# Adjacency, x1 and degree tiles of a four-layer graph network: a copy from one batch's tiles to another's replaced by two sets that take turns

## The chip, the cores and the metric

The kernel runs on one core of one Trainium2 chip. The metric is the time of one launch on the device in microseconds (us), lower is better.

## The reference

128 graphs of 128 nodes with 128 features each go through four stages, and every stage is followed by a residual sum and a LayerNorm. The first is a hyperbolic graph layer, the second a gated graph network with five layers (GRU), the third a degree-normalised graph convolution, the fourth a graph convolution with a LayerNorm ahead and a ReLU.

```python
x = _layernorm(x + _L0_gnn_ref(x, adj))
x = _layernorm(x + _L1_gnn_ref(x, adj, nodemask, weight, w_ih, w_hh, b_ih, b_hh))
x = _layernorm(x + _L2_gnn_ref(x, adj, W, b))
x = _layernorm(x + _L3_gnn_ref(x, adj, W_rel, b_rel, W_root, ln_gamma, ln_beta))
# L0: project(expmap0(adj @ logmap0(x)))
# L1: A = (adj != 0); five times: m = h @ weight[l]; agg = A.T @ m; h = GRU(agg, h); then h * mask
# L2: d = adj.sum(-1) - diag(adj); (d**-0.5 * adj * d**-0.5) @ (x @ W.T + b)
# L3: h = LN(x); x + relu((adj @ h) @ W_rel + b_rel + h @ W_root)
```

The adjacency, the node features after stage 0 (called x1) and the degrees d are thus wanted twice: by stage 0 and the start of stage 1 (the "pre" work), and again by stages 2 and 3 (the "post" work). All inputs and the output are float32.

## The kernel before, in words

The graphs are taken in batches of BG = 16, so NB = 8 batches; a batch is G = 4 groups of C = 4 graphs, and a tile of a group is 128 partitions by 4 x 128. The GRU of a batch takes S = 20 slots, one for each pair of a layer and a group: slot t works on layer t // 4 and group t % 4. Each engine's program is written out by hand as `for b in range(-1, NB + 2): for t in range(S): slot(b, t)` (L355 to L359), everything unrolled. Into the slots of batch b the pre work of batch b+1 and the post work of batch b-1 are laid; at which slot each step of them falls is set by the constants PRE_*, POST_* (L45 to L91) and, for the first and last batch, HEAD_* and TAIL_*. `due` (L314) turns a constant into the pairs of batch and group that a slot has to serve; group g falls one slot after group g-1. `ge` (L306) is a wait on a semaphore, left out when the value is zero or less.

What one slot of the GRU does: TensorE sums messages into p_agg (L1029), ScalarE and VectorE split that into float16 high and low parts (L638, L835), TensorE makes the gates (L1011 to L1015), ScalarE applies the nonlinearities (L631, L679, L704), VectorE and GpSimd combine them (L831, L495, L841, L845), ScalarE and GpSimd split the new state (L684, L577), and SyncE issues a DMA transpose of the pair, hs_st to n_st (L431), which the TensorE sum of the next layer reads. SyncE carries all other transfers too: loads of x and adj (L401, L405), the first transposes (L445), the output (L468), and the moves that the change is about.

Those moves exist because the pre work of batch b+1 writes while the post work of batch b still reads. In the kernel before there is one tile each of adjT_pre, x1_pre and deg_pre (degree and its power -0.5, dinv_pre), which pre work writes, and one of adjT_post, x1_post, deg_post and mask_post, which post work reads:

- In slot 5 SyncE copies 16 columns of maskT to mask_post (L437) and, group by group, x1_pre to x1_post (L441). In slots 8 to 11 (ADJ_MOVE) it copies adjT_pre to adjT_post, one group a slot (L463), after waiting for the last reader of the group, conv_ps, and its writer, adjT_ready.
- In slot 8 (DEG_MOVE) VectorE copies both halves of deg_pre, 128 x 32 elements, to deg_post (L925), after four waits.
- Readers of the copies: TensorE at L1066 and L1096 (adjT_post, slots 8 to 11 and 2 to 5 of the next batch), VectorE at L886 (x1_post and mask_post, slots 18, 19, 0, 1), L901 and L931 (degree_post, slots 3 to 6), GpSimd at L533 and L539 (dinv_post, slots 0 to 3).
- Writers that wait for a copy to be done: ScalarE at L624 for x1_pre (slots 16 to 19, waits for x1_post_in) and at L696 for adjT_pre (slots 10 to 13, waits for adjT_post_in), VectorE at L826 and GpSimd at L583 for the degrees (slots 10 to 13 and 13 to 16, wait for deg_moved).

In slot 8 ScalarE also loads the table for Ln (L641), and the table for the gates again at L679.

## Time and profile before

| | us |
|---|---|
| median of 3 runs | 1060.96 (1059.24 to 1061.06) |
| the profiled execution, its own time | 1059.56 |
| its span, first to last instruction | 1057.8 |
| TensorE / VectorE / ScalarE / GpSimd busy | 963.2 / 858.2 / 877.5 / 787.0 |
| mean granted clock of TensorE | 0.979 |

The span is what all views of the trace cover; the time of the execution is 1.8 us more. Busy time counts an engine's instructions only, with waits and DMA issues left out. An idle stretch is put down to whatever released the waiting instruction last. PE is TensorE's matmuls, PEld its weight loads, DVE is VectorE, ACT ScalarE, POOL GpSimd and SPq the queue of SyncE. The trace names the tiles x1_pre and x1_post "x_pre" and "x_post", since it leaves numbers out.

### The profile page before, as it was taken

How to read it: one execution, taken by the hardware profiler on the slowest of the kernel's cores; microseconds unless marked ns; L12 is line 12 of the kernel's file. 1: busy time of each engine (PE TensorE's matmuls, PEld its weight loads, DVE VectorE, ACT ScalarE, POOL GpSimd, SP SyncE). 2: the span in 40 equal slices, each digit the busy share in tenths (PEclk: the TensorE clock that was granted, in tenths of full speed). 3: DMA queues.
4: the chain of work that ended last, by engine and by line, in shares of the span. 5: the costliest groups of instructions: out<-in, count | busy, mean ns of one | idle time of the engine just before them, and what ended most of it. 6: DMA issues, size and time to landing. Idle time of an engine off the chain costs nothing.

```text
span 1057.8 us, 20798 instructions
## 1 busy us (share of the span) xinstructions
PE 963.2 (91%) x6252; PEld 604.3 (57%) x6252; DVE 858.2 (81%) x2742; ACT 877.5 (83%) x1994; POOL 787.0 (74%) x1070
## 2 busy tenths in 40 slices
PE   5498989999999989999899999999899998999955
PEld 3344645675556645576556755566455754666455
DVE  4657698888987898978988889878989789868665
ACT  7687989878998789788998789987898889976643
POOL 4755888778795897868886897958978688865472
PEclk9699999999999999999999999999999999999978
DMA  5244352324623454324523335234533332233201
GB/s 122 43 110 108 79 123 51 81 69 102 121 45 87 90 114 87 81 56 105 128 44 81 88 84 119 55 77 97 123 71 82 71 90 51 51 83 98 60 1 41
DMA packets 233534, 86.43 MB, mean 82 GB/s; under 512 B 173904, under 2 KB 225232, under 8 KB 233424
## 3 DMA queue, kind: packets, MB, share of 16 engines
q1 hardware_dynamic: 231968, 84.38, 35.8%
q8 instruction: 52, 0.85, 0.3%
q10 hardware_dynamic: 1456, 0.72, 0.3%
q14 instruction: 58, 0.48, 0.1%
HBM read 17.90 MB, written 8.39 MB: 25 GB/s over the span
## 4 chain that ended last, share of the span: by engine, by line
PE 39%; DVE 22%; POOL 19%; ACT 9%; issue 9%; DMA 1%; DVEq 0%; POOLq 0%; SPq 0%; ACTq 0%
POOL hs_st L577 5%; POOL d_s L495 5%; DVE h_st L845 3%; DVE p_z L841 3%; DVE res L901 3%; PE p_b L1065 3%; PE p_b L1066 3%; PE p_agg L1029 3%; PE p_a L1087 3%; DVE st L778 3%; POOL deg_pre L583 3%; PE p_n L1011 3%; POOL ball L565 2%; PE p_r L1015 2%; PE p_r L1012 2%
## 5 line engine op out<-in xcount | busy, mean ns | idle before, releaser
L577 POOL TENSOR_TENSOR hs_st<-h_st,hs_st 128x512 f16<-128x512 f32 x128 | 149.4, 1168 | 162.8 <-ACT hs_st L684 162.8
L831 DVE SCALAR_TENSOR_TENSOR p_n<-p_n,bias_hn,r_s 128x512 f32<-128x512 f32 x160 | 120.9, 756 | 119.4 <-ACT r_s L631 119.3
L495 POOL TENSOR_TENSOR d_s<-h_st,c_s 128x512 f32<-128x512 f32 x128 | 162.7, 1271 | 31.1 <-ACT c_s L704 31.0
L631 ACT ACTIVATE r_s<-p_r,bias_rz,down 128x512 f32<-128x512 f32 x160 | 125.0, 781 | 6.4 <-PE p_r L1015 6.3
L679 ACT ACTIVATE p_z<-p_z,bias_rz,down 128x512 f32<-128x512 f32 x160 | 119.8, 749 | 10.3 <-PE p_z L1015 9.0
L704 ACT ACTIVATE c_s<-p_n,bi,down 128x512 f32<-128x512 f32 x160 | 124.0, 775 | 0.3 <-PE p_n L1015 0.3
L684 ACT ACTIVATE hs_st<-h_st 128x512 f16<-128x512 f32 x128 | 80.2, 626 | 49.7 <-DVE h_st L845 49.5
L841 DVE TENSOR_TENSOR p_z<-p_z,d_s 128x512 f32<-128x512 f32 x160 | 110.5, 691 | 6.0 <-POOL d_s L495 4.8
L845 DVE TENSOR_TENSOR h_st<-p_z,c_s 128x512 f32<-128x512 f32 x160 | 110.6, 691 | 5.5
L835 DVE TENSOR_TENSOR agg_lo<-p_agg,agg_hi 128x512 f16<-128x512 f32 x160 | 109.2, 683 | 3.7 <-ACT agg_hi L638 1.6
L624 ACT ACTIVATE res<-res,ln 128x128 f32<-128x128 f32 x256 | 105.4, 493 | 6.6 <-POOL ln L539 4.9
L638 ACT ACTIVATE agg_hi<-p_agg 128x512 f16<-128x512 f32 x160 | 96.4, 603 | 16.7 <-PE p_agg L1029 16.5
L1011 PE MATMUL p_n<-agg_hi,v_hi 128*128 128x512 f16 x160 | 61.3, 383 | 33.5 <-DVE p_n L831 33.1
L1029 PEld LDWEIGHTS p_agg<-linked,n_st 128*128 128x128 f16 x1024 | 67.7, 98 | 32.9 <-DMA n_st<-hs_st 3.4
L1029 PE MATMUL p_agg<-linked,n_st 128*128 128x128 f16 x1024 | 78.1, 219 | 2.0 <-DMA n_st<-hs_st 2.0
L1011 PE MATMUL p_r<-agg_hi,v_hi 128*128 128x512 f16 x160 | 60.6, 379 | 0.0
L1012 PE MATMUL p_r<-agg_hi,v_lo 128*128 128x512 f16 x160 | 60.6, 379 | 0.0
L1015 PE MATMUL p_r<-agg_lo,v_hi 128*128 128x512 f16 x160 | 60.6, 379 | 0.0
L1011 PE MATMUL p_z<-agg_hi,v_hi 128*128 128x512 f16 x160 | 60.6, 379 | 0.0
L1012 PE MATMUL p_z<-agg_hi,v_lo 128*128 128x512 f16 x160 | 60.6, 379 | 0.0
L1015 PE MATMUL p_z<-agg_lo,v_hi 128*128 128x512 f16 x160 | 60.6, 379 | 0.0
L1012 PE MATMUL p_n<-agg_hi,v_lo 128*128 128x512 f16 x160 | 60.6, 379 | 0.0
(207 smaller groups left out, 2901.4 us busy)
## 6 DMA issues: line engine op xcount, KB each, us to landing
x_in<-in_x_dram SPq DMA_DIRECT2D x32, 256.0 KB, 3.4
adj_in<-in_adj_dram SPq DMA_DIRECT2D x32, 256.0 KB, 2.9
x_post<-x_pre SPq DMA_DIRECT2D x32, 256.0 KB, 2.5
adjT_post<-adjT_pre SPq DMA_DIRECT2D x32, 256.0 KB, 2.5
out_dram<-v SPq DMA_DIRECT2D x32, 256.0 KB, 2.5
n_st<-hs_st SPq DMA_TRANSPOSE x128, 3.1
hs_first<-n_first SPq DMA_TRANSPOSE x32, 3.6
res<-in_L_gnn_weight_dram ACTq DMA_DIRECT2D x1, 320.0 KB, 5.7
```

The source lines that it names most:

```text
L495: pool.tensor_tensor(d_s[:, u % 2], h_old[:, u % G], c_s[:, u % 2], ALU.subtract).then_inc(d_ready, 1)
L577: pool.tensor_tensor(hs_st[:, u % G, 1], h_st[:, u % G], hs_st[:, u % G, 0], ALU.subtract)\
L631: act.activation(r_s[:, t % 2], p_r[:, :], ACT.Sigmoid, bias=bias_rz[:, 0:1], scale=down[:, 0:1])\
L679: act.activation(p_zg[t % 2][:, :], p_zg[t % 2][:, :], ACT.Sigmoid, bias=bias_rz[:, 1:2], scale=down[:, 1:2]).then_inc(z_ready, 1)
L704: act.activation(c_s[:, u % 2], p_n[u % 2][:, :], ACT.Tanh, bias=bi[:, 2:3], scale=down[:, 2:3])\
L831: dve.scalar_tensor_tensor(out=p_n[t % 2][:, :], in0=p_n[t % 2][:, :], scalar=bias_hn[:, 0:1], in1=r_s[:, t % 2], op0=ALU.add, op1=ALU.mul ...
L841: dve.tensor_tensor(p_zg[u % 2][:, :], p_zg[u % 2][:, :], d_s[:, u % 2], ALU.mult).then_inc(zd_done, 1)
L845: dve.tensor_tensor(h_st[:, u % G], p_zg[u % 2][:, :], c_s[:, u % 2], ALU.add).then_inc(h_done, 1)
L1011: pe.matmul(bank[:, :], hi, xh, start=start, stop=False, skip_group_check=onto)
L1012: pe.matmul(bank[:, :], lo, xh, start=False, stop=False, skip_group_check=onto)
L1015: return pe.matmul(bank[:, :], hi, xl, start=False, stop=stop, skip_group_check=onto)
L1029: last = pe.matmul(p_agg[:, P * c:P * c + P], n_old[:, g, part, c], linked[:, g, P * c:P * c + P], start=(part == 0), stop=(part == 1))
```

## The change

The pairs of tiles become one tile each with a leading dimension of two. Batch p writes and reads half p % 2, so the half of batch p is free again for batch p+2. With that the DMA moves of x1, adjacency and mask, the VectorE copy of the degrees, the tiles *_post, and the semaphores of the moves go. The mask is read straight from maskT. The writers now wait for the last reader of the batch before last (v2_done, conv_ps, dinv_done), the readers for the writers themselves (x1_ready, dinv_done) or for nothing new where another wait implies it. The diff, with the lists of semaphore names cut:

```diff
--- before
+++ after
...
 PRE_PAIR = 17
-DEG_MOVE = 8
-ADJ_MOVE = 8
 PRE_DINV = 13
...
         adj_off = sb("adj_off", [P, 2, C, P])
-        adjT_pre = sb("adjT_pre", [P, G, C, P])
+        adjT = sb("adjT", [P, 2, G, C, P])
         x_tan = sb("x_tan", [P, 2, C, P])
         v1 = sb("v1", [P, G, C, P])
-        x1_pre = sb("x1_pre", [P, G, C, P])
+        x1 = sb("x1", [P, 2, G, C, P])
         act_junk = sb("act_junk", [P, C, P], F16)
...
         ball = sb("ball", [P, 4, BG])
-        deg_pre, deg_post = (sb(f"deg_{n}", [P, 2, BG]) for n in ("pre", "post"))
-        degree, dinv_pre = deg_pre[:, 0], deg_pre[:, 1]
-        degree_post, dinv_post = deg_post[:, 0], deg_post[:, 1]
+        degree, dinv = sb("degree", [P, 2, BG]), sb("dinv", [P, 2, BG])
         st1, st2, st3, st4 = (sb(f"st{i}", [P, BG, 6]) for i in range(1, 5))
...
-        adjT_post = sb("adjT_post", [P, G, C, P])
-        x1_post = sb("x1_post", [P, G, C, P])
-        mask_post = sb("mask_post", [P, BG])
         res = sb("res", [P, G, C, P])
...
         x_loaded, adj_loaded = sems("x_loaded", G), sems("adj_loaded", G)
-        adjT_post_in, x1_post_in = sems("adjT_post_in", G), sems("x1_post_in", G)
         n_turned, first_turned = sems("n_turned", G), sems("first_turned", G)
-        mask_in = sem("mask_in")
         out_stored = sems("out_stored", G)
-        names = """sumsq_done adj_off_done degree_done adjT_ps adjT_ready art_step art_ln_done dinv_pre_done
-            deg_moved x_tan_ready sup_ps sup_ready sup_sq_done ball_step v1_done st1_done mv1_ready x1_ready
+        names = """sumsq_done adj_off_done degree_done adjT_ps adjT_ready art_step art_ln_done dinv_done
+            x_tan_ready sup_ps sup_ready sup_sq_done ball_step v1_done st1_done mv1_ready x1_ready
             n_first_hi n_first_lo x1T_ps h_first_ready linked_ready
...
             ln1_ready ln2_ready ln3_ready ln3_back ln4_ready""".split()
-        (sumsq_done, adj_off_done, degree_done, adjT_ps, adjT_ready, art_step, art_ln_done, dinv_pre_done,
-         deg_moved, x_tan_ready, sup_ps, sup_ready, sup_sq_done, ball_step, v1_done, st1_done, mv1_ready, x1_ready,
+        (sumsq_done, adj_off_done, degree_done, adjT_ps, adjT_ready, art_step, art_ln_done, dinv_done,
+         x_tan_ready, sup_ps, sup_ready, sup_sq_done, ball_step, v1_done, st1_done, mv1_ready, x1_ready,
          n_first_hi, n_first_lo, x1T_ps, h_first_ready, linked_ready,
...
                                                hs_st[:, u % G].rearrange("p s w -> p (s w)")).then_inc(n_turned[u % G], 16)
-                if t == 5 and live(b):
-                    at, read = b * BG, G * b
-                    ge(sp, s_mask_turned, 1)
-                    ge(sp, v2_done, read)
-                    sp.dma_start(mask_post[:, :], maskT[:, bass.ds(at, BG)]).then_inc(mask_in, 16)
-                    for g in range(G):
-                        x1_there = G * b + g + 1
-                        ge(sp, x1_ready, x1_there)
-                        sp.dma_start(x1_post[:, g], x1_pre[:, g]).then_inc(x1_post_in[g], 16)
                 for p, g in pre(b, t, PRE_PAIR, HEAD_PAIR):
...
                     load_x(at, g)
-                if ADJ_MOVE <= t < ADJ_MOVE + G and live(b):
-                    g = t - ADJ_MOVE
-                    read, there = G * (b - 1) + g + 1, G * b + g + 1
-                    ge(sp, conv_ps, read)
-                    ge(sp, adjT_ready, there)
-                    sp.dma_start(adjT_post[:, g], adjT_pre[:, g]).then_inc(adjT_post_in[g], 16)
                 for q, g in post(b, t, POST_OUT + 1, TAIL_OUT + 1):
...
                         .then_inc(ln2_part, 1)
-                    ge(pool, deg_moved, q + 1)
+                    ge(pool, dinv_done, G * q + g + 1)
                     ge(pool, ln2_part, k0 + 3)
-                    pool.tensor_tensor(ln2[:, LN2_SCALE, part], ln2[:, RSTD, part], dinv_post[:, part], ALU.mult)\
+                    pool.tensor_tensor(ln2[:, LN2_SCALE, part], ln2[:, RSTD, part], dinv[:, q % 2, part], ALU.mult)\
                         .then_inc(ln2_part, 1)
...
                     ge(pool, ln2_part, k0 + 5)
-                    pool.tensor_tensor(ln2[:, LN2_SHIFT, part], ln2[:, SHIFT, part], dinv_post[:, part], ALU.add)\
+                    pool.tensor_tensor(ln2[:, LN2_SHIFT, part], ln2[:, SHIFT, part], dinv[:, q % 2, part], ALU.add)\
                         .then_inc(ln2_ready, 1)
...
                     ge(pool, n_first_hi, G * p + g + 1)
-                    pool.tensor_tensor(n_first[:, g, 1], x1_pre[:, g], n_first[:, g, 0], ALU.subtract)\
+                    pool.tensor_tensor(n_first[:, g, 1], x1[:, p % 2, g], n_first[:, g, 0], ALU.subtract)\
                         .then_inc(n_first_lo, 1)
...
                     ge(pool, degree_done, G * p + g + 1)
-                    ge(pool, deg_moved, p)
-                    pool.tensor_tensor(dinv_pre[:, part], degree[:, part], half16[:, 1, part], ALU.pow)\
-                        .then_inc(dinv_pre_done, 1)
+                    pool.tensor_tensor(dinv[:, p % 2, part], degree[:, p % 2, part], half16[:, 1, part], ALU.pow)\
+                        .then_inc(dinv_done, 1)
             run(slot)
...
                     ge(act, x1_ready, G * p + g + 1)
-                    act.activation(n_first[:, g, 0], x1_pre[:, g], ACT.Copy).then_inc(n_first_hi, 1)
+                    act.activation(n_first[:, g, 0], x1[:, p % 2, g], ACT.Copy).then_inc(n_first_hi, 1)
                 for m, u in following(b, t):
...
                     ge(act, ln1_ready, G * p + g + 1)
-                    ge(act, x1_post_in[g], 16 * p)
-                    apply(x1_pre, v1, ln1, g, x1_ready)
+                    ge(act, v2_done, G * (p - 2) + g + 1)
+                    apply(x1[:, p % 2], v1, ln1, g, x1_ready)
                 for q, g in post(b, t, POST_REL, TAIL_REL):
...
                     ge(act, adjT_ps, G * p + g + 1)
-                    ge(act, adjT_post_in[g], 16 * p)
-                    act.activation(adjT_pre[:, g].rearrange("p c i -> p (c i)"), p_a[:, :], ACT.Copy)\
+                    ge(act, conv_ps, G * (p - 2) + g + 1)
+                    act.activation(adjT[:, p % 2, g].rearrange("p c i -> p (c i)"), p_a[:, :], ACT.Copy)\
                         .then_inc(adjT_ready, 1)
...
                 for p, g in pre(b, t, PRE_DEG, HEAD_DEG):
-                    if g == 0:
-                        ge(dve, deg_moved, p)
                     ge(dve, adj_off_done, G * p + g + 1)
-                    dve.tensor_reduce(degree[:, C * g:C * g + C], adj_off[:, g % 2], AX.X, ALU.add)\
+                    ge(dve, dinv_done, G * (p - 2) + g + 1)
+                    dve.tensor_reduce(degree[:, p % 2, C * g:C * g + C], adj_off[:, g % 2], AX.X, ALU.add)\
                         .then_inc(degree_done, 1)
...
                     ge(dve, hT_ps, G * q + g + 1)
-                    ge(dve, mask_in, 16 * (q + 1))
-                    ge(dve, x1_post_in[g], 16 * (q + 1))
+                    ge(dve, s_mask_turned, 1)
+                    ge(dve, x1_ready, G * q + g + 1)
                     for c in range(C):
                         last = dve.scalar_tensor_tensor(out=res[:, g, c], in0=p_b[:, P * c:P * c + P],
-                                                        scalar=col(mask_post, g, c), in1=x1_post[:, g, c],
+                                                        scalar=col(maskT, G * q + g, c), in1=x1[:, q % 2, g, c],
                                                         op0=ALU.mult, op1=ALU.add)
...
                         last = dve.scalar_tensor_tensor(out=res[:, g, c], in0=res[:, g, c],
-                                                        scalar=col(degree_post, g, c), in1=p_a[:, P * c:P * c + P],
+                                                        scalar=col(degree[:, q % 2], g, c), in1=p_a[:, P * c:P * c + P],
                                                         op0=ALU.mult, op1=ALU.add)
...
                     bn(res, g, st3, st3_done, v3_done, G * q + g + 1)
-                if t == DEG_MOVE and live(b):
-
-                    ge(dve, dinv_pre_done, G * (b + 1))
-                    ge(dve, v3_done, G * b)
-                    ge(dve, ln3_step, LN3_STEPS * G * b)
-                    ge(dve, ln2_ready, G * b)
-                    dve.tensor_copy(deg_post[:, :, :], deg_pre[:, :, :]).then_inc(deg_moved, 1)
                 for q, g in post(b, t, POST_LN3, TAIL_LN3):
...
                     ge(dve, mv3_ready, i + 1)
-                    ge(dve, deg_moved, q + 1)
-                    dve.scalar_tensor_tensor(out=ln3[:, VAR_EPS, part], in0=degree_post[:, part], scalar=EPS,
+                    dve.scalar_tensor_tensor(out=ln3[:, VAR_EPS, part], in0=degree[:, q % 2, part], scalar=EPS,
                                              in1=mv3[:, part, 1], op0=ALU.mult, op1=ALU.add).then_inc(ln3_step, 1)
...
                         pe.matmul(o, x3T[:, g % 2, P * c:P * c + P], w_cat[:, 1], start=True, stop=False)
-                        last = pe.matmul(o, adjT_post[:, g, c], rel[:, g % 2, c], start=False, stop=True)
+                        last = pe.matmul(o, adjT[:, q % 2, g, c], rel[:, g % 2, c], start=False, stop=True)
                     last.then_inc(conv_ps, 1)
...
                     claim("a")
-                    turn(p_a, lambda c: x1_pre[:, g, c], C).then_inc(x1T_ps, 1)
+                    turn(p_a, lambda c: x1[:, p % 2, g, c], C).then_inc(x1T_ps, 1)
                     read_by("a", h_first_ready, G * p + g + 1)
...
                     ge(pe, x2_ready, G * q + g + 1)
-                    ge(pe, adjT_post_in[g], 16 * (q + 1))
                     claim("b")
                     for c in range(C):
-                        last = pe.matmul(p_b[:, P * c:P * c + P], res[:, g, c], adjT_post[:, g, c], start=True, stop=True)
+                        last = pe.matmul(p_b[:, P * c:P * c + P], res[:, g, c], adjT[:, q % 2, g, c], start=True, stop=True)
                     last.then_inc(z_ps, 1)
...
                     for c in range(C):
-                        last = pe.matmul(p_a[:, P * c:P * c + P], adjT_pre[:, g, c], x_tan[:, g % 2, c],
+                        last = pe.matmul(p_a[:, P * c:P * c + P], adjT[:, p % 2, g, c], x_tan[:, g % 2, c],
                                          start=True, stop=True)
...
```

## Rows read from the trace of the kernel before

**Rows 1.** The page, parts 1 and 3: busy us (share), and the DMA queue.
```profile
PE 963.2 (91%) x6252; PEld 604.3 (57%) x6252; DVE 858.2 (81%) x2742; ACT 877.5 (83%) x1994; POOL 787.0 (74%) x1070
...
q1 hardware_dynamic: 231968, 84.38, 35.8%
```
**Rows 2.** Windows, a batch each: length, busy PE, PEld, DVE, ACT, POOL, clock, DMA.
```profile
151.61:274.45 122.84, 116.72 (x778) 73.66 (x777) 106.36 (x340) 107.91 (x249) 98.05 (x132) 1.00 0.40 87
274.45:397.27 122.82, 116.95 (x778) 73.58 (x777) 106.38 (x340) 107.89 (x248) 98.05 (x132) 1.00 0.40 87
...
520.13:643.00 122.87, 116.97 (x778) 73.59 (x777) 106.23 (x340) 107.90 (x249) 98.09 (x132) 1.00 0.38 87
643.00:765.84 122.84, 116.73 (x778) 73.70 (x777) 106.26 (x340) 107.89 (x249) 98.05 (x132) 1.00 0.38 87
```
**Rows 3.** Chain of waits, 397 to 520 us, longest pieces: start, us, what.
```profile
414.78 1.17 ACT act_junk L651 x8
...
429.96 1.04 DVE res L901 x4
...
454.74 0.89 PE p_a L1087 x8
...
492.66 0.96 POOL deg_pre L583
```
**Rows 4.** DMA issues: tiles, count, KB each, median us to landing.
```profile
x_post<-x_pre SPq DMA_DIRECT2D x32, 256.0 KB, 2.5
adjT_post<-adjT_pre SPq DMA_DIRECT2D x32, 256.0 KB, 2.5
...
n_st<-hs_st SPq DMA_TRANSPOSE x128, 3.1
```
**Rows 5.** Timeline of SyncE's queue and GpSimd about slot 5: start, us.
```profile
440.30 2.54 SPq L441 DMA_DIRECT2D x_post<-x_pre  x4
444.33 18.63 SPq L431 DMA_TRANSPOSE n_st<-hs_st  x3
463.05 0.53 SPq L463 DMA_DIRECT2D adjT_post<-adjT_pre  x1
...
443.14 1.16 POOL L577 TENSOR_TENSOR hs_st<-h_st,hs_st 128x512 f16<-128x512 f32 x1 [0.43 <-ACT hs_st L684]
```
**Rows 6.** A transpose and its reader in the first batch; the late ones.
```profile
87.47 1.28 SPq L431 DMA_TRANSPOSE n_st<-hs_st  x1
91.06 0.61 PE L1029 MATMUL p_agg<-linked,n_st 128*128 128x128 f16 x8
...
168.57 4.75 DMA n_st<-hs_st
...
173.36 0.62 PE L1029 MATMUL p_agg<-linked,n_st 128*128 128x128 f16 x8 [1.04 <-DMA n_st<-hs_st]
...
659.95 4.72 DMA n_st<-hs_st
```
**Rows 7.** Timeline, VectorE and GpSimd about slot 8: start, us, idle before.
```profile
457.95 0.16 DVE L925 COPY deg_post<-deg_pre 128x32 f32<-128x32 f32 x1
...
462.38 0.76 DVE L831 SCALAR_TENSOR_TENSOR p_n<-p_n,bias_hn,r_s 128x512 f32<-128x512 f32 x1 [3.16 <-ACT r_s L631]
...
460.53 1.16 POOL L577 TENSOR_TENSOR hs_st<-h_st,hs_st 128x512 f16<-128x512 f32 x1 [6.58 <-ACT hs_st L684]
```
**Rows 8.** Timeline, GpSimd's d_s and VectorE's L931 in slot 4.
```profile
432.19 1.28 POOL L495 TENSOR_TENSOR d_s<-h_st,c_s 128x512 f32<-128x512 f32 x1
...
432.44 1.04 DVE L931 SCALAR_TENSOR_TENSOR ln<-deg_post,mv 128x4 f32<-128x4 f32 x1
```
**Rows 9.** Chain of waits, 425 us: steps ahead of L389 and L931.
```profile
425.24 0.05 DVEq L309
...
425.73 0.02 issue
425.75 0.37 DVE ln L931
```

## The prediction

> **What bounds the kernel now.** I read the page's busy shares first. TensorE is busy for 91% of the span and VectorE for 81%, and the transfers of the one busy queue take 35.8% of the sixteen DMA engines' time [rows 1]. No engine is full all the time, so a share alone names no bound. The next view is the table of windows, each from the start of L631 in slot 0 of a batch to the same point of the next. The reader should see that a batch takes 122.82 to 122.87 us, whichever it is [rows 2]. The schedule is in a steady cycle whose length is set by one closed chain. Anything off that chain costs nothing, and anything on it is paid once per batch.
>
> So the chain of waits of one such batch comes next, from 397 to 520 us [rows 3]. It runs through ScalarE (squares of x_in and the LN applications, slots 1 to 3), then VectorE (L901, bn_stats, the LN3 sums, slots 3 to 6), then TensorE without a gap (slots 7 to 12, its matmuls 0.22 us apart), then GpSimd (the pow instructions, x_tan, hs_st and d_s, slots 12 to 19). I went through all of that batch's chain pieces: no transfer, no SyncE step and no L925 is among them.
>
> **Part 1: 64 moves of 256 KB and 8 of the mask (8 KB) go.** The first are x_post and adjT_post, 32 each, 2.5 us to landing [rows 4]: 16.8 MB read and written again, a fifth of the 84.38 MB on the queue. Three things could be gained.
>
> (a) SyncE's time. A move occupies its queue for some 0.5 to 0.6 us. In slot 5 one mask move and four x1 moves stand together, and the next transpose of the state pair is behind them. The x1 moves end at 442.84; that transpose is issued at 444.33, and what it waits for, the GpSimd instruction L577, ends at 443.14 + 1.16 = 444.30 [rows 5]. So SyncE was idle for 1.5 us and the transpose starts 0.03 us after its data, moves or not. In slots 8 to 11 one adjacency move of 0.53 us stands alone between two transposes. Over the whole trace I set the 128 transposes beside their L577: each starts 0.02 to 0.03 us behind it. Gain: 0.
>
> (b) The engines' waits on moved tiles. The moves are issued at slots 5 and 8 to 11; their readers stand at slot 18 and at slot 2 of the next batch, 13 slots or more later. Their writers return at slots 16 and 10. The nearest pair is the adjacency move of slot 8+g and L696 of slot 10+g, two slots, some 9.6 us or more, against 2.5 us. Gain: 0. What takes these waits' place is older still: x1_ready two slots ahead of v2, v2_done and conv_ps of the batch before last. conv_ps of batch p-2 comes at slot 8+g and L696 wants it at slot 10+g, after ScalarE itself waited for the same count in slot 8+g (L645). Nothing queued behind these waits is held.
>
> (c) Contention. In the first batch, whose slots are nearly bare, the transpose issued at 87.47, while the x1 moves of 84.6 to 87.2 were still landing, has its reader at 91.06, with no idle time before it [rows 6]. The usual landing is 3.1 us [rows 4] and the room 91.06 - 87.47 = 3.59 us. The latest-landing transposes are on the whole chain, at 168.57 and 659.95, with 4.75 and 4.72 us, and TensorE idled 1.04 us before the first one's reader [rows 6]. No move is near them. They lie 1.65 us over the usual. If the change removed both and all of it counted, that would be 3.3 us. I take 0: the two batches that hold them take 122.84 us each, like the rest [rows 2], so ScalarE's work in those slots ends later anyhow. A rule speaks for more. The Trainium skill (DMA: Bandwidth & Descriptors, "Issuing engines are not separate DMA queues") has all transfers of a core interleave on the same 16 engines; by it the moves lengthen the transposes that they meet and their removal gives time back, at most the idle time on DMA in the trace. The batches' equal lengths speak against any of it reaching the end.
>
> **Part 2: the copy of degrees (L925) goes.** It is 8 instructions of 0.165 us, 1.3 us in all. In slot 8 it stands at 457.95; VectorE then idles 3.16 us before L831 at 462.38, waiting for ScalarE's r_s, and GpSimd idles 6.58 us around it [rows 7]. ScalarE carries the table loads of Ln and Sigmoid in that slot. The cover is 3.16 us against 0.165; with the cover gone it would cost 1.3 us. Gain taken: 0.
>
> Here a rule of the Trainium skill bears. SBUF — State Buffer, "Who interferes with whom", makes the port pair that VectorE and GpSimd share an exclusive lock for a whole instruction, and names the fp32 copy among those that take it. By it, removal frees GpSimd too. The trace has the lock the other way round: L931, 128x4 elements, took 1.04 us from 432.44 and ended at 433.48, as GpSimd's d_s of 432.19 + 1.28 = 433.47 ended [rows 8]. But by rows 7 GpSimd had nothing to run beside the copy, so the rule adds nothing to the sum.
>
> **Part 3: waits.** Gone are 32 before L1096 (TensorE), 32 before L931 (VectorE), 28 before L583 (GpSimd) and 29 with the copy; 7 go and 24 come on VectorE at L826. On ScalarE, at L696 and L624, the swap leaves 4 fewer each, and at v2 and LN2 one takes the place of another. No row prices a satisfied wait. From above: L389 has three waits and a 0.05 us queue step ahead of it; from below: L931 has two and starts 0.02 us after the instruction before it [rows 9]. So a satisfied wait costs 0 to 0.05 us. I take 0, by L931, which is one of the very instructions changed. The upper end is 92 x 0.05 = 4.6 us of gain. The 24 added lie in slots 10 to 13; at 0.05 us they would cost at most 1.2 us, and VectorE is not on the chain there [rows 3]. L931 starting earlier would help little, as its end is set by d_s [rows 8].
>
> **Part 4: the same work on other addresses.** Tile sizes per batch, shapes and order of the compute instructions stay. I cost it at nothing. The clock granted is full in the steady windows (1.00 [rows 2]) and no matmul changes.
>
> **The sum.** 1059.56 (the profiled execution, 1057.8 of span and 1.8 around it) - 0 = 1059.6 us. The median of the runs shown is 1060.96, 1.4 above it, and all four executions average 1060.2. As nothing is removed from the chain, I expect the median of a new set between these, and say 1060.5 us. About 0.2%, or 2.1 us, is what a measurement of this kernel can tell from no change.
>
> **Rivals.**
>
> Faster (A), some of it is on the chain after all: the copies' 1.3 us, the waits' up to 4.6, the late transposes' 3.3. All together 9.2, so 1051.8 us; the likelier part, copies and half of the waits, gives 1060.96 - 1.3 - 2.3 = 1057.4. For: 20% less traffic, and the chain changes engines four times a batch. Against: the copy's 3.16 us of cover, L931's gap of 0.02, the equal batches. The part of it that meets late transposes alone would give 1060.96 - 3.3 = 1057.7; I give it 0.04 of A's 0.14. That part is what the rule on shared DMA engines would make of the change.
>
> Slower (B), a late transpose where there is no room. The transposes have 3.59 us of room in the nearly bare slots of the first and the last batch against 3.1 us of landing, and one took 4.75 [rows 6]. The trace has a single packet of instruction code beside that one. A shorter program has its code fetched at other moments, and one late landing in such a slot costs TensorE 4.75 - 3.59 = 1.16 us, where TensorE, VectorE and ScalarE hand on directly. It decides from two such hits: 2.3 us, 1063.3 us. Three make 1064.4. For: it is seen twice in 128 transposes. Against: by my count of the trace only 12 of the 128 have 3.45 to 3.61 us of room and nothing to absorb a delay, so the expected cost is 2 x 12/128 x 1.16 = 0.2 us.
>
> Not done as said (C): a copy or a move could be left. The diff has none left; below 1%, inside the 0.78, as the time would be the same.
>
> **Chances.** Nothing measurable 0.78; A by more than 0.2% 0.14; B, with the lock of rows 8 shifting against the kernel as its smaller partner, 0.08. Hence faster 0.14, same 0.78, slower 0.08. The likeliest case alone spans 1058.8 to 1063.1, the 0.2% about the median. The range reaches down to 1057.0, past A's likelier part, and up to 1063.4, B's two hits.
>
> **What would show it.** The page after should have q1 at about 84.38 - 16.8 = 67.6 MB with no x_post, adjT_post or mask_post. The three batch windows should still be 122.8 long, with L831 idle a little longer in slot 8, L931 still ending with d_s, and transposes 0.03 us behind L577. If a batch is shorter by 0.3 us or more, a step of mine that says "hidden" is wrong: then the chain of slots 3 to 6 or 12 to 19 has to show it. If batches are equal and the total differs, it is the first or the last batch, and the transposes there are where to look.

## The result, and the profile after

The changed kernel took 1062.95 us (median of 14 runs, 1062.21 to 1064.33), the kernel before on the same chip 1060.43 (14 runs, 1059.16 to 1061.33). The ratio is 1.0026, with a 95% interval of 1.0018 to 1.0035: a slowdown of 1.9 to 3.7 us. The profiled execution has a span of 1061.6 us against 1057.8.

First the page of the kernel after, parts 1, 3 and 6, in the columns of [rows 1, 4].

```profile
PE 962.9 (91%) x6252; PEld 604.7 (57%) x6252; DVE 860.9 (81%) x2734; ACT 877.6 (83%) x1994; POOL 785.6 (74%) x1070
...
q1 hardware_dynamic: 221600, 67.53, 31.9%
...
n_st<-hs_st SPq DMA_TRANSPOSE x128, 3.1
```

The change does what it says. The queue carries 67.53 MB instead of 84.38, and VectorE runs eight instructions fewer. But VectorE is busy 2.7 us longer, although 1.3 us of copies are gone. Fewer instructions and more busy time means that some instruction got longer.

Next the table of windows of the kernel after: length, then busy time of PE, PEld, DVE, ACT and POOL, clock, DMA share and GB/s. Each row goes from r_s of one slot to r_s of the same slot a batch later. (A slip of the prediction: the windows of [rows 2] start at r_s of slot 19, not of slot 0, and these at slot 17. A period has the same length from wherever it is taken, so no number changes.)

```profile
141.44:265.84 124.40, 116.89 (x777) 73.63 (x776) 107.70 (x339) 108.25 (x249) 97.68 (x133) 1.00 0.34 69
265.84:388.65 122.81, 116.96 (x777) 73.61 (x776) 105.92 (x339) 107.83 (x249) 97.98 (x133) 1.00 0.37 70
388.65:511.47 122.82, 116.72 (x778) 73.68 (x776) 106.07 (x339) 107.84 (x248) 97.98 (x133) 1.00 0.34 70
511.47:635.81 124.34, 117.13 (x778) 73.51 (x776) 107.64 (x339) 108.22 (x248) 97.61 (x133) 1.00 0.36 69
635.81:758.63 122.82, 116.82 (x778) 73.65 (x776) 106.24 (x339) 107.85 (x248) 97.97 (x133) 1.00 0.33 70
```

Three of these five still take 122.8 us as before [rows 2]. The other two take 124.40 and 124.34: 1.55 us more each, 3.1 together. In both VectorE is busy 1.4 to 1.8 us longer and GpSimd 0.3 less. The granted clock is 1.00 in both and there is no more DMA traffic.

To find the place I took the start of every r_s (one a slot) and subtracted that of the kernel before. The steps of this difference over 0.06 us:

```
start of the first slot                          -0.38 us
batch 0, slot 9                                  +0.23
batch 0 slot 19, batch 1 slot 0, batch 1 slot 1  +0.79 +0.70 +0.10
batch 3 slot 19, batch 4 slot 0, batch 4 slot 1  +0.74 +0.70 +0.09
behind the last slot                             +1.04
```

So the time is lost in slots 18 and 19 ahead of batches 1 and 4. What differs there is one instruction of VectorE. Here are the lines view's rows for it, first of the kernel before (L941, the tensor_scalar that makes `linked` from adj_in; the columns are count, minimum/median/maximum ns, first and last start)

```profile
L941 DVE TENSOR_SCALAR linked<-adj_in x32: 393/424/754, 43.4 to 895.0; 128x512 f16<-128x512 f32 x32
```

and then of the kernel after, where the same line is L907:

```profile
L907 DVE TENSOR_SCALAR linked<-adj_in x32: 393/422/1352, 43.2 to 897.8; 128x512 f16<-128x512 f32 x32
```

The work and the median are the same, but the maximum went from 754 to 1352 ns. The timeline shows why. The kernel before, about slot 18 ahead of batch 1 (start, us, engine; VectorE's lines, then GpSimd's):

```profile
142.65 0.16 DVE L807 SCALAR_TENSOR_TENSOR ball<-ball 128x4 f32<-128x4 f32 x1
142.75 0.76 DVE L831 SCALAR_TENSOR_TENSOR p_n<-p_n,bias_hn,r_s 128x512 f32<-128x512 f32 x1
...
147.74 0.38 DVE L389 BATCH_NORM_AGGREGATE mv<-st 128x2 f32<-128x6 f32 x4
148.04 0.39 DVE L941 TENSOR_SCALAR linked<-adj_in 128x512 f16<-128x512 f32 x1
...
146.81 1.27 POOL L495 TENSOR_TENSOR d_s<-h_st,c_s 128x512 f32<-128x512 f32 x1
148.04 1.41 POOL L548 TENSOR_TENSOR n_first<-x_pre,n_first 128x512 f16<-128x512 f32 x1
```

The kernel after, the same place, and the same pair ahead of batch 4:

```profile
142.48 0.16 DVE L782 SCALAR_TENSOR_TENSOR ball<-ball 128x4 f32<-128x4 f32 x1
142.94 0.76 DVE L805 SCALAR_TENSOR_TENSOR p_n<-p_n,bias_hn,r_s 128x512 f32<-128x512 f32 x1 [0.29 <-issue]
...
147.70 0.38 DVE L380 BATCH_NORM_AGGREGATE mv<-st 128x2 f32<-128x6 f32 x4
148.00 1.35 DVE L907 TENSOR_SCALAR linked<-adj_in 128x512 f16<-128x512 f32 x1
...
146.68 1.28 POOL L471 TENSOR_TENSOR d_s<-h_st,c_s 128x512 f32<-128x512 f32 x1
147.91 1.17 POOL L524 TENSOR_TENSOR n_first<-x,n_first 128x512 f16<-128x512 f32 x1
...
518.15 1.18 DVE L907 TENSOR_SCALAR linked<-adj_in 128x512 f16<-128x512 f32 x1 [0.16 <-issue]
...
516.66 1.27 POOL L471 TENSOR_TENSOR d_s<-h_st,c_s 128x512 f32<-128x512 f32 x1
517.90 1.15 POOL L524 TENSOR_TENSOR n_first<-x,n_first 128x512 f16<-128x512 f32 x1
```

Two instructions become ready as GpSimd's d_s ends: VectorE's `linked` and GpSimd's n_first. Count from the start of d_s. Before, both start after 1.23 us: VectorE takes 0.39 us and GpSimd 1.41. After, GpSimd starts after 1.23 and VectorE after 1.32: GpSimd takes 1.17 and VectorE 1.35. N_first ends at 147.91 + 1.17 = 149.08, and `linked` at 149.35, some 0.27 behind it, as if it had stood still until n_first was nearly done. Whoever is first keeps its speed and the other waits. Before, VectorE won in all seven batches in which the pair meets, with a start within 3 ns of GpSimd's. After, it lost in two, because it came 0.09 us late in one and 0.25 in the other. In the remaining five its start lies 0 to 17 ns behind GpSimd's and it still keeps its 0.39 us. So the hand-over bears a lateness of 0.02 us and not one of 0.09.

Why it came late is in the rows marked "issue", where the engine waits for nothing that the profile shows. L831 followed L807 by 0.10 us before; its counterpart L805 followed L782 by 0.46 after, with 0.29 us of idle time. At 518.15 a gap of 0.16 us stands right ahead of L907. I counted each engine's stream in the built program, wait steps included. The wait step ahead of L805 at 142.94 is number 321 of VectorE and L907 at 518.15 is number 1601: each gap falls on a step past a multiple of 64 (320, 1600). Other such gaps are behind 1088, 2240, 2368 and 2624 after, and behind 1472, 1728 and 2624 before; they delay the next step by 0.13 to 0.35 us each, against the same step of other batches, and where nothing is close they are absorbed. The change takes 37 of VectorE's 3419 steps away, so another instruction stands at each of those numbers.

Two smaller things. The transposes' rival of the prediction came true, once. The timeline of SyncE and of TensorE's reader, kernel after:

```profile
87.08 1.23 SPq L422 DMA_TRANSPOSE n_st<-hs_st  x1
...
91.83 0.34 PE L995 MATMUL p_agg<-linked,n_st 128*128 128x128 f16 x3 [0.99 <-DMA n_st<-hs_st]
```

and its landing, from the chain of waits of the kernel after:

```profile
87.08 4.70 DMA n_st<-hs_st
```

It landed after 4.70 us instead of 3.1 and TensorE idled 0.99 us, but only 0.23 us of it reached the slot table (batch 0, slot 9). Five of the 128 transposes after took 4.6 us or more, against three before; the other four left no step. And the +1.04 us behind the last slot goes with the granted clock of the tail. Windows of 10 us there, before:

```profile
1010.00:1020.00 10.00, 7.66 (x44) 7.26 (x45) 4.84 (x29) 6.72 (x16) 4.92 (x16) 0.66 0.01 2
...
1030.00:1040.00 10.00, 8.44 (x47) 8.02 (x46) 2.36 (x12) 5.16 (x12) 2.13 (x6) 0.64 0.01 2
```

and after, 3 us later:

```profile
1013.00:1023.00 10.00, 7.72 (x40) 7.33 (x41) 4.52 (x24) 6.50 (x15) 4.73 (x16) 0.60 0.01 2
...
1033.00:1043.00 10.00, 8.44 (x40) 8.02 (x41) 1.99 (x8) 4.33 (x10) 2.56 (x6) 0.57 0.00 0
```

The clock is 0.66 and 0.64 there before and 0.60 and 0.57 after. From the last r_s to the end of the span it is 56.6 us before and 57.6 after. In the profiles of the experiments below it is 55.9 to 56.3 us for the four kernels that keep the time of before, three of which have the whole change in them. So it does not follow the change itself. Nor does it follow a loss in the batches: it is 56.8 to 57.6 in five kernels with one, but 56.4 and 55.9 in experiments 9 and 10, the second and third slowest of all. What sets the granted clock there wasn't tried. The medians differ by 2.5 us, less than the 3.3 us of steps with 1.0 of tail, so I don't count it as a loss of its own.

### The profile page after: what moved, and what is told of

Same layout as the page of the kernel before. It is cut to its first block, busy times and chain, and to the rows that moved or that the text cites. A ratio compares the mean times of both kernels' runs of the same rounds, so it can differ in the third digit from the quotient of the medians.

```text
span 1061.6 us, 20618 instructions
## 1 busy us (share of the span) xinstructions
PE 962.9 (91%) x6252; PEld 604.7 (57%) x6252; DVE 860.9 (81%) x2734; ACT 877.6 (83%) x1994; POOL 785.6 (74%) x1070
## 3 DMA queue, kind: packets, MB, share of 16 engines
q1 hardware_dynamic: 221600, 67.53, 31.9%
## 4 chain that ended last, share of the span: by engine, by line
PE 48%; DVE 21%; POOL 11%; ACT 10%; issue 6%; DMA 2%; DVEq 0%; POOLq 0%; SPq 0%; ACTq 0%
PE p_agg L995 4%; PE p_n L977 3%; PE p_r L981 3%; PE p_r L978 3%; PE p_r L977 3%; PE p_a L916 3%; PE p_n L981 3%; PE p_n L978 3%; DVE res L875 3%; PE p_b L1031 3%; PE p_z L981 3%; PE p_z L978 3%; PE p_z L977 3%; DVE st L753 3%; POOL d_s L471 3%
## 5 line engine op out<-in xcount | busy, mean ns | idle before, releaser
L805 DVE SCALAR_TENSOR_TENSOR p_n<-p_n,bias_hn,r_s 128x512 f32<-128x512 f32 x160 | 120.9, 755 | 119.8 <-ACT r_s L606 119.5
L809 DVE TENSOR_TENSOR agg_lo<-p_agg,agg_hi 128x512 f16<-128x512 f32 x160 | 109.2, 682 | 3.6 <-ACT agg_hi L613 1.4
L977 PEld LDWEIGHTS p_n<-agg_hi,v_hi 128*128 128x128 f16 x160 | 15.5, 97 | 79.9 <-DVE p_n L805 69.8
```

Source lines behind the costliest of these rows:

```text
L805: dve.scalar_tensor_tensor(out=p_n[t % 2][:, :], in0=p_n[t % 2][:, :], scalar=bias_hn[:, 0:1], in1=r_s[:, t % 2], op0=ALU.add, op1=ALU.mul ...
L977: pe.matmul(bank[:, :], hi, xh, start=start, stop=False, skip_group_check=onto)
```

## The experiments

Theory 1: the loss is two lost races of `linked` against n_first, 1.55 us each, set off by where VectorE's instructions stand in its stream. Neither the moves nor the work of the copy matter. Rivals: the moves' removal (other traffic, late transposes); the tiles' other addresses; the waits that the change added. "Steps" are those of the slot table, against the kernel before.

**1. Only the degree part: the copy goes, the moves stay** (the kernel before with the diff's lines of degree and dinv alone):

```diff
-                    dve.tensor_copy(deg_post[:, :, :], deg_pre[:, :, :]).then_inc(deg_moved, 1)
...
+                    ge(dve, dinv_done, G * (p - 2) + g + 1)
```

> The kernel before with the degree part of the change alone: the degrees and their powers turn in two halves, the copy on VectorE and its waits go, all DMA moves stay. Theory 1 (place in VectorE's stream): the loss comes from the 37 instructions and wait steps missing from VectorE's stream, which moves short gaps before every 64th instruction to places where VectorE must reach L941 before GpSimd starts n_first. Then this kernel has the whole loss: 1062.9 us, with L941 of batches 1 and 4 at 1.2 to 1.35 us instead of 0.4 to 0.5. Theory 2 (moves and new waits on x1 and the adjacency): this kernel is as the one before, 1060.4 us.

Measured 1063.87 us (5 runs), ratio 1.0041 (1.0029 to 1.0054). The lines view and the timeline have the same race, lost by the same 0.09 us:

```profile
L929 DVE TENSOR_SCALAR linked<-adj_in x32: 393/428/1348, 43.3 to 898.1; 128x512 f16<-128x512 f32 x32
```

```profile
148.37 1.35 DVE L929 TENSOR_SCALAR linked<-adj_in 128x512 f16<-128x512 f32 x1
...
148.28 1.15 POOL L546 TENSOR_TENSOR n_first<-x_pre,n_first 128x512 f16<-128x512 f32 x1
```

The steps are +0.79 +0.70 +0.10 and +0.75 +0.70 +0.09, as in the full change, beside smaller ones of +0.36 (batch 0, slot 9) and +0.14. The whole loss comes with this part, with every DMA move in place. The late transpose comes with it too: the one issued at 87.32 landed after 4.83 us. In experiment 2, where the moves are gone, the transpose at that place is not late. So neither the traffic of the moves nor its removal makes it late. Other edits bring it and take it away too: experiment 7 has it, 3 and 8 don't.

**2. Only the moves go, the copy stays** (x1, adjacency and mask in turn, 72 moves gone):

```diff
-                        sp.dma_start(x1_post[:, g], x1_pre[:, g]).then_inc(x1_post_in[g], 16)
...
-                    sp.dma_start(adjT_post[:, g], adjT_pre[:, g]).then_inc(adjT_post_in[g], 16)
```

> The kernel before with the other part of the change alone: x1 and adjacency turn, mask read from maskT, all 72 DMA moves go; the copy of the degrees on VectorE and its waits stay, so VectorE's stream keeps its 3419 instructions, each at its old number. Theory 1: 1060.4 us as before, L941 of all batches at 0.4 to 0.5 us. Theory 2: 1062.9 us.

Measured 1060.24 us (11 runs), ratio 1.0004 (0.9995 to 1.0013). No step in any slot. The timeline has the tie as before, and VectorE wins it:

```profile
147.95 0.40 DVE L921 TENSOR_SCALAR linked<-adj_in 128x512 f16<-128x512 f32 x1
...
147.95 1.41 POOL L528 TENSOR_TENSOR n_first<-x,n_first 128x512 f16<-128x512 f32 x1
```

Taking a fifth of the queue's bytes away is worth nothing here, and the tiles' other addresses cost nothing.

**3. The kernel before with 62 idle wait steps on VectorE in slots 0 to 6 of batch 0.** Together with experiment 1 it asks whether positions alone, with no work added or removed, can do it.

```diff
+                if b == 0 and t in (1, 2, 3, 4, 5, 6):
+                    for _ in range(18):
+                        dve.wait_ge(s_const, CONSTS)
+                if b == 0 and t in (0,):
+                    for _ in range(16):
+                        dve.wait_ge(s_const, CONSTS)
```

(Two waits make one step.)

> The kernel before with 62 more wait steps on VectorE, all for a count long reached, in slots 0 to 6 of batch 0, where VectorE idles about 2 us a slot. They do no work. The stream is shifted by 62, that is by minus 2 modulo 64, so that in batch 1 the 64th-instruction place is the same one (just before L831 of slot 17) as in the changed kernel. Theory 1: the race in slots 17 and 18 around batch 1 is lost, L941 there takes 1.2 to 1.35 us, and the time is 1060.4 + 1.5 = 1061.9 us, more if another batch is hit too. Theory 2: 1060.4 us.

Measured 1064.38 us (5 runs), ratio 1.0044 (1.0032 to 1.0057). It is slower, as expected, but by 4.5 us and not by 1.5, and not at the place expected. No gap fell ahead of batch 1. One fell at 756.52, and behind it an instruction of 4 columns, 0.16 us elsewhere, lost to d_s. Timeline:

```profile
756.52 0.31 DVE L389 BATCH_NORM_AGGREGATE mv<-st 128x2 f32<-128x6 f32 x3 [0.20 <-issue]
757.34 1.18 DVE L807 SCALAR_TENSOR_TENSOR ball<-ball 128x4 f32<-128x4 f32 x1
...
757.24 1.27 POOL L495 TENSOR_TENSOR d_s<-h_st,c_s 128x512 f32<-128x512 f32 x1
```

The step here is +1.92 us, and the race is only a part of it. TensorE stood idle for 2.62 us, against 1.32 at this place before, and then its clock fell. Timeline and windows:

```profile
759.25 0.61 PE L1017 MATMUL p_n<-agg_hi,v_hi 128*128 128x512 f16 x1 [2.62 <-DVE p_n L837]
...
759.00:761.00 2.00, 1.75 (x5) 0.64 (x6) 1.97 (x4) 1.69 (x4) 1.92 (x5) 0.50 0.98 267
```

The granted clock is 0.50 there, 1.2 GHz, against 1.00, 2.4 GHz, before, and the matmuls take 0.61 to 0.63 us instead of 0.38. Then come +0.70 +0.70 +0.10 from two lost races of `linked` (1.22 and 1.25 us), and +0.47 +0.42 in batch 6, slots 16 and 17, where a gap of 0.23 us stands ahead of another instruction of 4 columns that lost to d_s. Batch 0, where the idle steps stand, shows no step. So positions alone, with 62 idle steps, cost 4 us, but which multiple of 64 gets a gap is not what I had taken.

**4. The kernel after with 2 more wait steps on VectorE in slot 3 of batch 0**, to move the gap of number 321 off L805.

```diff
+                if b == 0 and t in (3,):
+                    for _ in range(4):
+                        dve.wait_ge(s_const, CONSTS)
```

> The changed kernel with 2 more wait steps on VectorE (counts long reached) in slot 3 of batch 0. That puts the instructions of batch 1 back at the numbers of the kernel before. Theory 1: the race around batch 1 is won again, -1.5 us; the one of batch 4 is decided by a place now 2 instructions before L907 and stays lost or not: 1061.4 us, or 1059.9 if both are won. Theory 2: 1062.9 us as the changed kernel.

Measured 1062.73 us (5 runs), ratio 1.0034 (1.0021 to 1.0046): the gain that I expected did not show. The race ahead of batch 1 was won again (0.39 us), the one ahead of batch 4 still lost, and a new one appeared. Timeline:

```profile
747.14 0.31 DVE L380 BATCH_NORM_AGGREGATE mv<-st 128x2 f32<-128x6 f32 x3 [0.22 <-issue]
747.71 1.24 DVE L787 TENSOR_SCALAR ball<-sup_sq 128x4 f32<-128x4 f32 x1
...
747.66 1.27 POOL L471 TENSOR_TENSOR d_s<-h_st,c_s 128x512 f32<-128x512 f32 x1
```

It costs +0.48 +0.42 us. The steps and a start later by 1.04 us than after's make up for the 1.6 us won. Part of the theory held (one pair of losses is one gap's), the total did not: every shift puts gaps on other instructions. The start is that of the profiled execution, which at 1064.37 us was the slowest of the five. The median is 2.8 us above the kernel before on the same chip, where that of the changed kernel was 2.5 above, and the two intervals overlap.

**5. A hold, in the wrong place.** The kernel after with GpSimd's n_first made to wait for VectorE's `linked` of the next group, so that VectorE can't lose.

```diff
+                    if p > 0 and g < G - 1:
+                        ge(pool, linked_ready, G * p + g + 2)
```

> The changed kernel with one more wait on GpSimd: n_first of group g (not the last group, not the first batch) waits until VectorE has finished L907 of group g+1. Nothing else is touched. It takes the race away: VectorE always goes first. Theory 1: L907 takes 0.4 to 0.5 us in every batch, the time falls by the two losses of 1.5 us, 1062.9 - 3.0 = 1059.9 us, at or a little below the kernel before. If the losses were a symptom of something else (theory 2: the moves' absence or new waits) the time stays at 1062.9 us or gets worse by the hold.

Measured 1111.78 us (5 runs), ratio 1.0486 (1.0472 to 1.0500). My reading of the pairing was wrong: the partner of n_first in the race is `linked` of the same group. That of the next comes a slot later, and GpSimd stood still for it: slots 18, 19 and 1 took 8.06, 7.85 and 7.98 us, against 5.0, 5.0 and 6.14 before.

**6. The hold in the right place**, everything else of the change as it is.

```diff
+                    if p > 0 and g < G - 1:
+                        ge(pool, linked_ready, G * p + g + 1)
```

> The changed kernel with the hold put right: n_first of group g waits for VectorE's L907 of the same group (groups 0 to 2, not the first batch), the one that it races with, instead of the next group's, which comes a slot later. Theory 1: L907 takes 0.4 to 0.5 us in every batch, the time is 1062.9 - 3.0 = 1059.9 us, like the kernel before. Theory 2 (not a race): 1062.9 us.

Measured 1060.49 us (11 runs), ratio 1.0007 (0.9999 to 1.0016). Timeline and lines view:

```profile
148.14 0.40 DVE L909 TENSOR_SCALAR linked<-adj_in 128x512 f16<-128x512 f32 x1
...
148.68 1.15 POOL L526 TENSOR_TENSOR n_first<-x,n_first 128x512 f16<-128x512 f32 x1 [0.59 <-DVE linked L909]
```

```profile
L909 DVE TENSOR_SCALAR linked<-adj_in x32: 391/412/754, 43.2 to 895.2; 128x512 f16<-128x512 f32 x32
```

The maximum is 754 ns again, a value of the first batch, and the steps of 1.55 us are gone, with the copy and the moves still gone. The gaps are not gone. They stand at the same instructions as in the kernel after, for example ahead of batch 1 (timeline):

```profile
143.08 0.76 DVE L807 SCALAR_TENSOR_TENSOR p_n<-p_n,bias_hn,r_s 128x512 f32<-128x512 f32 x1 [0.30 <-issue]
```

So the gaps cost the 1.55 us only by way of the race. What is left is +0.10 us at batch 1, +0.28 at batch 4 and +0.17 in batch 7. Batch 0's slot 9 still has its +0.23 from the late transpose, so that rival's 0.2 us is in a kernel whose time is that of before.

**7. The same hold in the kernel of experiment 3.**

> The kernel before with the 62 idle wait steps and the same hold. In the trace without the hold L941 lost twice, both in batch 6 (0.70 + 0.70 + 0.10 us), and other small VectorE instructions lost to GpSimd's d_s (1.9 and 0.9 us), which the hold does not touch. Theory 1: 1064.4 - 1.5 = 1062.9 us. If the hold did nothing here, 1064.4 us.

Measured 1063.96 us (5 runs), ratio 1.0036 (1.0024 to 1.0049). The steps of +0.70 +0.70 became +0.20 +0.20. The step from L807 against d_s stayed (+2.11, again with the granted clock at 0.50 behind it), since nothing holds that pair. The trace shows the hold at work; the time doesn't. It was expected 1.5 us lower, at 1062.9. Against the kernel before on its own chip it is 4.4 us slower, experiment 3 was 4.5, and the intervals overlap. In the profiled execution the tail was 0.85 us longer, nearly the 1.0 of the two steps. The hold takes away what it guards, and the other pairs remain.

**8. The kernel after with steps added so that `linked` has the numbers of before** (343, 767, 1191, 1615 and so on, for group 1 of each batch; after had 341, 761, 1181, 1601).

```diff
+                if t == 8 and live(b):
+                    for _ in range(8 if b else 4):
+                        dve.wait_ge(s_const, CONSTS)
```

> The changed kernel with idle wait steps on VectorE (counts long reached) at the head of slot 8 of every batch, 2 in batch 0 and 4 in each later one, where VectorE idles 3 us. L907 of group 1 then has the same number in VectorE's stream in every batch as L941 has in the kernel before (343, 767, 1191, 1615, ...). The copy, its waits and the moves stay gone. Theory 1: all races are won, L907 at 0.4 to 0.5 us in every batch, 1060.4 us. Theory 3 (the copy's 0.165 us or a wait itself kept VectorE and GpSimd in step, not the place of the instructions): 1062.9 us.

Measured 1060.65 us (11 runs), ratio 1.0006 (0.9998 to 1.0015). Lines view:

```profile
L910 DVE TENSOR_SCALAR linked<-adj_in x32: 392/423/750, 43.7 to 896.3; 128x512 f16<-128x512 f32 x32
```

No order, wait or instruction of the race is touched; VectorE only has 30 idle steps more. All the races are won and the steps of 1.55 us are gone. The gaps have moved as well. None stands ahead of L910 or at number 321, and two are back where the kernel before has them, behind 1472 and 1728. Timeline:

```profile
476.34 0.76 DVE L808 SCALAR_TENSOR_TENSOR p_n<-p_n,bias_hn,r_s 128x512 f32<-128x512 f32 x1 [0.22 <-issue]
...
549.95 0.32 DVE L380 BATCH_NORM_AGGREGATE mv<-st 128x2 f32<-128x6 f32 x3 [0.20 <-issue]
```

One loss is new, +0.85 and +0.28 us in batch 0, slots 9 and 10. TensorE idled 2.08 us ahead of its p_n at 95.37, against 1.89 before, and then the granted clock fell to 0.50; in the kernel before it is 1.00 there. Windows:

```profile
96.00:98.00 2.00, 2.00 (x6) 0.62 (x5) 1.80 (x6) 1.46 (x3) 0.03 (x1) 0.50 0.03 8
```

Even with that in the profiled execution, the interval of the ratio includes 1. This is the experiment that decides for the positions and against the work removed.

**9. A change meant to gain: dinv later.** The chain of waits of before names GpSimd's pieces, L583 among them [rows 3]. If they set the pace, taking L583's step out of slots 13 to 16 gives time back.

```diff
-PRE_DINV = 13
+PRE_DINV = 26
```

> The changed kernel with the power of the degrees (L558, 1.0 us on GpSimd, 4 a batch) moved from slots 13 to 16, where GpSimd sets the pace, to slots 6 to 9 of the next batch's turn, where it idles 3 to 6 us a slot; its reader comes at slot 0 of the batch after. Two halves of the tile make that legal: the kernel before needed the power before its copy in slot 8. If GpSimd's 0.97 us pieces on the chain are what sets slots 13 to 16, up to 4 x 0.97 us a batch go, 7 batches: 27 us at most; another engine will be near, so I expect half, 1050 us. If they are not on the true chain, 1063 us, give or take 3 us for races.

Measured 1085.48 us (4 runs), ratio 1.0241 (1.0227 to 1.0255): wrong by its sign. A slot's length is from its r_s to the next one's. By that count the power ran in slots 14 to 17 and now runs in slots 6 to 10, which took it in at no cost: 35.7 us together, as before. Slots 14 and 16 kept their lengths (5.18 and 5.98 us), so the pieces named there were not what held them. Slot 15 gained 0.6 us (6.38 to 5.81). The loss is in slots 17 to 19, which got no work: they went from 5.0 each to 6.16, 7.30 and 5.70. (In batch 3 slot 18 is 7.58, with the gap behind number 1600 in it.) In every batch `linked` took 1.19 us in slot 16 and 1.25 in slot 18, so a change of GpSimd's timing alone, with no gap there, turns such a race for good. That these lost races make up the loss of the three slots is argued, not shown: the hold of experiment 10 takes some away and leaves most of the loss. In the lines view the median of `linked` rises to 528 ns:

```profile
L907 DVE TENSOR_SCALAR linked<-adj_in x32: 392/528/1257, 43.5 to 921.5; 128x512 f16<-128x512 f32 x32
```

**10. Experiment 9 with the hold and one pow for two in LN3:**

```diff
-PRE_DINV = 13
+PRE_DINV = 26
...
-                    pool.tensor_tensor(ln3[:, RSTD, part], ln3[:, LN3_SUM, part], half16[:, 1, part], ALU.pow)\
+                    pool.tensor_tensor(ln3[:, 2:7:4, part], ln3[:, 0:5:4, part],
+                                       half16[:, 1, part].unsqueeze(1).broadcast_to([P, 2, C]), ALU.pow)\
```

> The changed kernel with the hold, the moved power of the degrees, and the two powers of LN3 (L485 and L491, 1.0 us each on GpSimd, 4 a batch) made by one instruction on two rows. Slots 2 to 6 have GpSimd busy all the time, so up to 1 us a slot goes there; VectorE is nearly as full. Expected: below after_dinv26 by 5 to 15 us. If VectorE alone sets slots 3 to 6, as after_dinv26 less 3 us for the races.

Measured 1076.9 us (5 runs), ratio 1.0162 (1.0148 to 1.0176), with slots 17 and 18 at 12.8 to 13.3 us together, against 10.0 before. In the four batches with more than 13 us the granted clock fell to 0.50 there. It is better than experiment 9 by 8.6 us, within the 5 to 15 expected, but far from a gain, and its parts weren't tried one by one.

**11. Experiment 6 with the LN3 sums of VectorE behind the next slot's L809.** The prediction put slots 3 to 6 down to VectorE.

```diff
-POST_LN3 = 3
+POST_LN3 = 4
```

(The block of the LN3 sums also moves up within the slot, and TAIL_LN3 goes from 4 to 5.)

> The changed kernel with the hold on n_first, and with VectorE's LN3 sums (bn_aggr, L931 and L934 of the kernel before) put behind L809 of the next slot instead of at the slot's end. At the slot's end L931 waits for GpSimd's d_s to give up the port they share, 0.7 to 0.9 us in three of four slots; behind L809 d_s is over. If VectorE sets slots 3 to 6, up to 3 x 0.85 us a batch go, 7 batches: 18 us, so 1042 us at best. But GpSimd is busy all through these slots and needs the sums for its powers: if it sets the pace as well, 1060 us; if a small VectorE instruction now meets another GpSimd one, up to 1 us a slot more, 1080 us.

Measured 1060.22 us (11 runs), ratio 1.0001 (0.9992 to 1.0010). Slot 3 stays at 6.17 us, slot 4 goes from 5.80 to 5.98, slot 5 from 6.33 to 5.96 and slot 6 from 7.54 to 7.39. That is 0.3 us a batch gained, where up to 2.6 were expected. In batch 2 slot 6 took 8.94, with the granted clock at 0.50 in a part of it, which takes 1.5 us of the gain back. VectorE's sums alone don't set these slots either. None of the eleven beats the kernel before.

## Why the prediction was right and wrong

**Wrong: that the change comes out within 0.2%.** It costs 1.9 to 3.7 us. The step that failed is the bound of parts 2 and 3 that taking work away can't cost anything: the copy was a gain of 0 to 1.3 us, and a satisfied wait 0 to 0.05. For the instructions themselves nothing measured speaks against these prices. Experiment 8 has the copy and its waits gone and is at 1.0006; experiment 2 has the moves and theirs gone and is at 1.0004. What I did not price is that 37 steps fewer move every later instruction of VectorE to another place in its stream, that short gaps of 0.13 to 0.35 us sit at some of those places, and that one hand-over of the cycle has a margin between 0.02 and 0.09 us, by the latest start that won and the earliest that lost. Two lost races of 1.55 us are what the runs showed in place of the gain or nothing.

**Luck in the number.** 1062.95 us lies inside the stated range, 1057.0 to 1063.4, and even inside the span given for no change, 1058.8 to 1063.1. The top of the range was set by two hits of late transposes, of which one came, at a fifth of its price, and the span for no change was worked about 1060.96 while the kernel before measured 1060.43 here. The mechanism was wrong all the same.

**Half seen: the lock.** Part 2 read [rows 8] rightly: a VectorE instruction ends as GpSimd's ends. It then concluded that this "adds nothing to the sum", because GpSimd had nothing beside the copy. The lock was looked at where the edit stands, and not where else in the batch it is decided by a tie. L907/L941 was not considered. The chances carried "the lock of rows 8 shifting against the kernel" as the smaller partner of rival B, without a place or a price of its own. It had a place, `linked` of slots 17 and 18, and a price of 1.55 us a pair of slots. The Trainium skill (SBUF — State Buffer, "Who interferes with whom") makes the port pair shared by VectorE and GpSimd an exclusive lock, counts tensor_scalar among those that can take it, and says that issue order and not the shape decides who blocks. The runs agree: 0.39 us for the winner, 1.18 to 1.35 for the loser. The order of issue is seen only down to some 0.02 us, as VectorE kept its 0.39 us in ties where GpSimd's start is up to 17 ns the earlier. By that rule the race should have been a rival by itself.

**Wrong in what it stood on: the equal batches.** [Rows 2] showed batches of 122.82 to 122.87 us, and I took them as a robust cycle in which anything off the chain is free. They were equal because one tie, 3 ns wide at its starts, fell the same way seven times. Equal periods show that a cycle repeats, not how much it can bear. Nor did the longest pieces of the chain show what sets the pace, as experiments 9 and 11 found: the gains of up to 27 and 18 us that were read off it were not there to be had.

**Right: part 1.** The moves are worth nothing, on SyncE, in the waits and in traffic. Experiment 2 has them gone alone, with no step over 0.06 us in any of 160 slots. The page after has 67.53 MB, where 67.6 was foretold.

**Right: part 4,** the addresses. Experiments 2 and 8 have the new tiles and the time of before.

**Rival A** got nothing: no kernel here was faster. **Rival B**'s mechanism was real and smaller than priced: a landing of 4.70 us cost TensorE 0.99 us and the batch 0.23, against 1.16 in the prediction. It asked for two such hits for 1063.3 us; there was one. Nor were they as rare as it counted: it took two late transposes of the trace before, which has a third, 4.61 us at 904.62. The hit does not follow the moves, as experiments 1 and 2 show. The total came near that of B for another reason. **Rival C** is out, by the page.

**What was to show it** did. The text said that with equal batches and another total the first or last batch would be the place, and with unequal ones a step called hidden is wrong. The batches are unequal, two of them by 1.55 us.

**What stays open.** Why only some multiples of 64 have a gap, and what makes it. That it is the supply of instructions is only argued, from the place at a fixed spacing and from the label "issue". I could name the gaps of a trace, but experiments 3 and 4 show that I could not foretell them. They do repeat: the gap of 0.16 us ahead of `linked` number 1601 is there in all seven traces whose VectorE stream has the 3382 steps of the kernel after (after and experiments 1, 5, 6, 9, 10 and 11), at times from 516.83 to 538.84 us. So it belongs to the place in the stream and not to the time. The second loss of each pair (at 153.80 and 523.78) has no gap of its own. Wherever the first was lost (after, experiments 1, 3 and 4, six times in all) the second was lost too, and in experiment 9 the second was lost alone; that it follows from the first is read from the order in time, and not tried by itself. At the losses of `linked` TensorE's clock is 1.00. But stretches at 0.50 stand behind steps of experiments 3, 7, 8, 10 and 11, and what they cost wasn't tried by itself.

## What to carry to other kernels

In a loop written out by hand, look for places where two engines that lock each other out become ready at the same moment, and give their order a wait instead of leaving it to a tie. Until then any edit, even one that only removes idle work, can cost some microseconds far from where it stands. And before you call a change of 0.2% the effect of its work, run it once with the instructions kept at their old positions, as experiment 8 does.

## What the runs showed of the hardware

A tensor_scalar from 128x512 float32 to float16 took 0.39 us, and 1.18 to 1.35 beside a GpSimd tensor_tensor that had started up to 0.25 us earlier. An instruction of 128x4 elements, 0.16 us alone, took 1.18 and 1.24 beside d_s of 1.27. When VectorE was first or tied, GpSimd's n_first took 1.41 instead of 1.15 to 1.17. A lost race is thus worth up to 1 us to VectorE, and a won one costs GpSimd 0.25.

VectorE's stream has gaps that delay it by 0.13 to 0.35 us, on the step past a multiple of 64 or the one beside it. Only a few of the multiples have one, and which ones changes with the stream: 1472, 1728 and 2624 before, 320, 1088, 1600, 2240, 2368 and 2624 after. Kernels with the same stream show them at the same numbers, whatever the time. GpSimd's and VectorE's hand-over decides what each is worth: nothing, or up to 1.6 us. Where it left TensorE idle for 2.62 us (experiment 3), the granted clock then fell from 1.00 to 0.50, and the step came to 1.92 us.
